# One program block for four stages of a two-layer graph network, with work of the next stage inside the last rounds

**Profiler page.** How to read it: one execution, slowest core, us unless ns; L and a number is a source line. 1 busy time by engine, 2 the same in 40 slices (tenths; PEclk the granted TensorE clock), 3 DMA queues, 4 the chain that set the end, 5 groups by cost and what they waited for, 6 DMA issues and landing times. The chain is left out here.

```text
span 1845.3 us, 48700 instructions
## 1 busy us (share of the span) xinstructions
PE 1752.3 (95%) x20864; PEld 1330.1 (72%) x20864; DVE 1508.0 (82%) x1860; ACT 1184.0 (64%) x1447; POOL 51.1 (3%) x83
## 2 busy tenths in 40 slices
PE   4999969999999999999999999978999899999998
PEld 3444439999999999999999999974444344444443
DVE  4696459999999999999999999966666677777774
ACT  2633358999989999989999999946777211111010
POOL 0012100000000000000000000000000000000000
PEclk8999989999999999999999999998999999999999
DMA  8576527455565455565552533335553544443320
GB/s 277 186 265 223 166 62 280 160 180 171 170 225 197 160 178 179 166 238 178 178 161 84 212 102 100 101 99 164 176 182 116 152 114 114 114 114 103 104 80 32
DMA packets 191042, 289.06 MB, mean 157 GB/s; under 512 B 80520, under 2 KB 113544, under 8 KB 181736
## 3 DMA queue, kind: packets, MB, share of 16 engines
q1 hardware_dynamic: 171384, 244.48, 41.8%
q0 software_dynamic: 9360, 34.87, 5.8%
q10 hardware_dynamic: 10208, 8.54, 1.5%
HBM read 219.50 MB, written 68.35 MB: 156 GB/s over the span
## 5 line engine op out<-in xcount | busy, mean ns | idle before, releaser
L948 PE MATMUL PS<-vt,mm 128*128 128x130 f16 (+1 forms) x8192 | 941.7, 221 | 0.2 <-issue 0.2
L948 PE MATMUL PS<-vt,mp 128*128 128x130 f16 (+1 forms) x8192 | 920.0, 221 | 10.8 <-issue 6.1
L809 ACT ACTIVATE stp<-srow,bias_j 128x1024 fp8e4<-128x1024 f32 x768 | 808.0, 1143 | 11.3 <-PEq L319 6.9
L948 PEld LDWEIGHTS PS<-vt,mp 128*128 128x128 fp8e4 x8192 | 709.3, 98 | 12.2 <-issue 12.2
L948 PEld LDWEIGHTS PS<-vt,mm 128*128 128x128 fp8e4 x8192 | 710.0, 98 | 0.0
L870 DVE TENSOR_TENSOR mp<-stp,region 128x1024 int32<-128x1024 int32 x256 | 312.0, 1219 | 26.2 <-PE PS L948 10.0
L876 DVE TENSOR_TENSOR mm<-mp,region 128x1024 int32<-128x1024 int32 x256 | 311.5, 1217 | 0.0
L1420 ACT ACTIVATE region<-PS 128x512 f32<-128x512 f32 x64 | 38.2, 597 | 354.6 <-PE PS L1306 354.6
L1306 PE MATMUL PS<-gt,fused 128*128 128x512 f16 x1024 | 226.2, 379 | 0.0
L854 DVE TENSOR_SCALAR stp<-srow,negd_j 128x1024 uint8<-128x1024 f32 x256 | 191.0, 746 | 4.5 <-PEq L319 4.5
L1306 PEld LDWEIGHTS PS<-gt,fused 128*128 128x128 fp8e4 x1024 | 100.2, 98 | 120.8
(11 more groups left out here) (148 smaller groups left out, 1270.3 us busy)
## 6 DMA issues: line engine op xcount, KB each, us to landing
vt<-vals_dram SPq DMA_DIRECT2D x256, 272.0 KB, 3.1
adj_in<-in_adj_dram SPq DMA_DIRECT2D x64, 1024.0 KB, 5.4
vals_dram<-parts POOLq DMA_DIRECT2D x32, 544.0 KB, 3.9
srow<-s_rows_dram SPq DMA_DIRECT2D x32, 512.0 KB, 4.1
maskT_dram<-region SPq DMA_DIRECT2D x8, 2048.0 KB, 10.6
region<-maskT_dram SPq DMA_DIRECT2D x16, 1024.0 KB, 12.1
region<-x_self_dram POOLq DMA_DIRECT2D x32, 512.0 KB, 5.0
attn_dram<-o_sb SPq DMA_DIRECT2D x32, 256.0 KB, 4.9
```

The lines of the kernel that those rows point to most:

```text
L809: last = nc.scalar.activation(stp[:, n % SRING, j, :].bitcast(FP8), srow[:, r % 2, :], ACT.Relu, bias=bias_j[:, h, t:t + 1], scale=BIG, sa ...
L948: last = nc.tensor.matmul(PS[:, k, o:o + n], branch[:, g % RING, j, q // 2 * P:(q // 2 + 1) * P].bitcast(FP8), vt[:, t, v:v + n], start=fi ...
```

**Starting point.**

| | before |
|---|---|
| median of 3 runs | 1844.74 us |
| profiled execution, its own time | 1847.22 us |
| its span in the profile | 1845.3 us |
| TensorE busy (PE) | 1752.3 us, 95% |
| VectorE busy (DVE) | 1508.0 us, 82% |
| ScalarE busy (ACT) | 1184.0 us, 64% |
| GpSimd busy (POOL) | 51.1 us, 3% |
| granted TensorE clock, mean | 0.978 of full |

**Computes.**

```python
h = relu(layernorm(x))                      # layer 0: graph attention
h = (h @ W.T).reshape(n, 8, 64)
e = leaky_relu(e_src[:, None, :] + e_dst[None, :, :], 0.2)
e = where(adj + eye > 0, e, -inf)
x = x + einsum('ijh,jhd->ihd', softmax(e, axis=1), h).reshape(n, 512)
h = relu(layernorm(x))                      # layer 1: mean over neighbours
agg = (adj > 0) @ h / max(deg, 1)
combined = concat([h @ W_self + b_self, agg @ W_nb + b_nb])
x = x + relu(combined @ W_comb + b_comb)
```

**Modification.** All four blocks become one. The body of each stage is a function that each engine calls in turn, and new waits stand between the stages.

```diff
-        with ExitStack() as ctx:            # four of these, one a stage
-            with nc.Block() as block: ...
+        with nc.Block() as block:
+            @block.sync
+            def _(sp):
+                first_sync(sp)
+                rounds_sync(sp)
+                project_sync(sp)
+                last_sync(sp)
+            @block.tensor
+            def _(pe):
+                first_tensor(pe)
+                rounds_tensor(pe)
+                project_tensor(pe)
+                last_tensor(pe)
...
```

The buffers of the stages are cut from one array (`arena`); those of the rounds lie where those of the first stage lay. The opening reads x in eight batches of four tiles (before: eight transfers, statistics by eight tiles), and builds the identity by one store of a 128x129 array and one read with stride:

```diff
-        XQ = NT // 4
+        XQ = 4
-        MA = 5
+        MA = 2
-    act.dma_start(ident_d, identf[:]).then_inc(ident_in, 16)
-    act.wait_ge(ident_in, 16)
-    act.dma_start(bass.AP(tensor=ident_d.tensor, offset=0, ap=[[P + 1, P], [1, 1]]), one[:]).then_inc(ident_in, 16)
-    act.wait_ge(ident_in, 32)
-    act.dma_start(identf[:], ident_d).then_inc(ident_in, 16)
+    sp.dma_start(ident_d, identz).then_inc(ident_in, 16)
+    load_tiles(0)
+    sp.wait_ge(ident_in, 16)
+    sp.dma_start(identf[:], bass.AP(tensor=ident_d.tensor, offset=0, ap=[[P, P], [1, P]])).then_inc(ident_in, 16)
+    sp.dma_start(Wl, W...).then_inc(w_in, 16)
...
     statistics(0)
+    coefficients(0)
     dve.wait_ge(ident_in, 32)
...
-    coefficients(0)
```

MA is the number of mask tiles packed among the transposes; the others are packed among the value products. The 18 weight pieces follow the value products, and the last NLATE are evacuated inside round 0:

```diff
-        NLATE = 3
+        NLATE = 8
     for t in range(NT):
         product(t)
-        if t < KB - MA:
-            mask_tile(MA + t)
-        for n in FUSE_AT.get(t, ()):
-            fuse(pe, n, B_F)
+        if t < 2:
+            mask_tile(MA + t)
+        elif t % 2 == 0 and t // 2 + 1 < KB - MA:
+            mask_tile(MA + t // 2 + 1)
+    pe.wait_ge(stage_ready, 2 * KB)
+    for n in range(2 * NF):
+        fuse(pe, n)
```

The projection's first chunk in the last rounds (the third block did this at its start; the loads of chunk 0 stood behind the last round's masks):

```diff
+    if r == R - 6 and g == NG - 1:                   # sync
+        sp.wait_ge(mask_out[NB - 2], 32)
+        sp.wait_ge(mm_ready, (NB - 1) * H * NG)
+        sp.wait_ge(o_out, (NB - 1) * H * 16)
+        for e in range(2):
+            load_x(sp, e, e)
+            load_attention(sp, e, e)
...
+    if r == R - 6 and g == NG - 2:                   # vector
+        degrees(dve)
+    if R - 5 <= r < R - 1 and g == NG - 2:
+        residual(dve, 0, 0, 0, r - (R - 5))
+    if r == R - 1 and g == 1:
+        variances(dve, 0)
+    if r == R - 1 and g == 4:
+        coefficients1(dve, 0, 0)
...
+    if r == R - 1 and g == 2:                        # scalar
+        root1(act, 0)
...
+    act.wait_ge(mm_ready, (R - 1) * NG + NG // 2)
+    normalise1(act, 0, 0, 0)
+    normalise1(act, 1, 0, 1)
     copy_out(R - 1)
```

The transposes of the projection go to banks 6 and 7 (before: 0 and 1), its products to banks 0 to 3. TensorE's order at the end of the projection and in a tile of the last stage (`project_tensor`, `last_tensor`):

```diff
+    pe.wait_ge(stage_ready, 2 * NT)
+    transposes(0, 0)
+    pe.wait_ge(acc_ready, (R + 1) * NBK)
...
+    pe.wait_ge(tl_ready, 3 * (TH - 1))
     multiply(BX + w, quarter(e, 0, 0, kk), B11, True)
-    multiply(BY + w, S[:, w, S1].bitcast(FP8), T1, True)
-    multiply(BX + w, S[:, w, S2].bitcast(FP8), T2, False)
     multiply(BZ + w, quarter(e, 0, 1, kk), B21, True)
+    pe.wait_ge(tl_ready, 3 * TH)
+    multiply(BX + w, S[:, w, S2].bitcast(FP8), T2, False)
+    multiply(BY + w, S[:, w, S1].bitcast(FP8), T1, True)
     multiply(BX + w, S[:, w, S3].bitcast(FP8), T3, False)
```

More of the change, by code:

```diff
@@ L36 @@
 BIG = float(2 ** 96)
+SIZE = {F32: 4, I32: 4, BF16: 2, FP16: 2, U8: 1}
 IB = 1024
@@ L230, in fuse @@
                 for c in range(FC):
-                    last = nc.tensor.matmul(bank, bwide[:, i * FC + c, :], Wc[:, c, :], start=c == 0, stop=c == FC - 1)
+                    last = nc.tensor.matmul(bank, bwide[:, i * FC + c, :], Wc[i][:, c, :], start=c == 0, stop=c == FC - 1)
             else:
@@ new lines, in build @@
+        top[0] = WORK
+        XTb = carve(NT - XT1, F)
+        parts = carve(4, H, VALW, dt=FP16)
+        WT = carve(FC, F)
+        val = carve(2, 2 * F)
+        den4 = carve(NT, H, 4, dt=FP16)
+        den = den4.rearrange("p t h (s i) -> p t h s i", s=2)
+        bpm = carve(NT, H, 2)
+        Wa = carve(FC, 2 * H)
+        a_col = carve(2, FC)
+        a_blk = carve(FC, 2 * H)
+        rstd = carve(NT)
+        nmr = carve(NT)
+        red = carve(1)
+        identz = WT[:, 0, 0:P + 1]
@@ new lines, in build @@
+        stats = bias_row[:, 0:6 * NT].rearrange("p (t c) -> p t c", c=6)
+        mv = bias_row[:, 6 * NT:8 * NT].rearrange("p (t c) -> p t c", c=2)
+        ve, sd, tmp = (bias_row[:, (8 + i) * NT:(9 + i) * NT] for i in range(3))
+        loops = carve(NT, dt=I32)
+        dmax = carve(H)
+        dall = carve(H)
+        bcol = carve(2 * FC)
+        Wl = adj_in[:, 2, :].bitcast(F32).rearrange("p (c f) -> p c f", c=FC)
+        h0 = val.rearrange("p e (s f) -> p (e s) f", s=2)
+        ds_T = parts.rearrange("p e h v -> p (e h v)").bitcast(F32)[0:2 * H, 0:N]
@@ new lines, in build, with part, val_words, first_sync @@
+        d_v = d_s[:, :, 0:H].rearrange("p t h -> p h t")
+        s_v = d_s[:, :, H:2 * H].rearrange("p t h -> p h t")
+        dall_b = dall.unsqueeze(2).to_broadcast([P, H, NT])
+        def part(t, i):
+            return parts[:, t % 4].rearrange("p h (s v) -> p (h s) v", s=2)[:, :, i * DE:i * DE + D]
+        def val_words(t):
+            return val[:, t % 2].rearrange("p (h s d) -> p (h s) d", h=H, s=2)
+        def first_sync(sp):
+            def load_tiles(b):
+                sp.dma_start(xts(b * XQ, XQ), x[b * XQ * P:(b + 1) * XQ * P, :].rearrange("(t p) f -> p t f", p=P)).then_inc(x_in[b], 16)
+            sp.wait_ge(ident_set, 2)
+            sp.dma_start(ident_d, identz).then_inc(ident_in, 16)
+            load_tiles(0)
+            sp.wait_ge(ident_in, 16)
+            sp.dma_start(identf[:], bass.AP(tensor=ident_d.tensor, offset=0, ap=[[P, P], [1, P]])).then_inc(ident_in, 16)
+            sp.dma_start(Wl, W.rearrange("(c p) f -> p c f", p=P)).then_inc(w_in, 16)
+            with nc.allow_non_contiguous_dma(reason="columns of the attention vectors"):
+                for i, a in enumerate((a_dst, a_src)):
+                    sp.dma_start(a_col[:, i], a.rearrange("h d -> (h d)").rearrange("(c p) -> p c", p=P)).then_inc(a_in, 16)
+            for b in range(1, NX):
+                load_tiles(b)
+            for n in range(2 * MA + 3):
+                if n == 2:
+                    sp.wait_ge(w_ps, 3)
+                load_half(sp, n)
+            sp.wait_ge(sT_ready, NT // SB)
+            sp.dma_start(s_rows.rearrange("b h i -> h b i"), ds_T[H:2 * H, :].rearrange("h (b i) -> h b i", b=NB)).then_inc(s_out, 16)
+            for n in range(2 * MA + 3, 2 * KB + 2):
+                load_half(sp, n)
+            sp.wait_ge(s_out, 16)
+            load_srow(sp, 0)
+            load_srow(sp, 1)
+            def load_first(g):
+                for i in range(4):
+                    sp.wait_ge(vals_out[i], 16 * (g + 1))
+                load_values(sp, 0, g)
+            def load_weights(dst, src, done):
+                sp.dma_start(dst, src.rearrange("(c p) f -> p c f", p=P)).then_inc(done, 16)
+            load_first(0)
+            load_first(1)
+            load_first(2)
+            sp.wait_ge(h_ps, W_FREE)
+            load_weights(Wp, W_self, wp_in[0])
+            load_weights(Wc[0], W_comb[0:F, :], wc_in[0])
+            sp.wait_ge(cast_done, 2 * KB)
+            load_weights(Wc[1], W_comb[F:2 * F, :], wc_in[1])
+            for g in range(3, 6):
+                load_first(g)
+            sp.wait_ge(fused_ps, FC)
+            load_weights(Wp, W_nb, wp_in[1])
+            for g in range(6, NG):
+                load_first(g)
@@ new lines, in first_scalar, with root, normalise, transposed @@
+        def first_scalar(act):
+            def root(b):
+                ts = slice(b * XQ, (b + 1) * XQ)
+                act.wait_ge(var_ready, b + 1)
+                nc.scalar.activation(sd[:, ts], ve[:, ts], ACT.Sqrt).then_inc(sd_ready, 1)
+            def normalise(t):
+                act.wait_ge(norm_ready, 6 * (t // XQ + 1))
+                if t >= 4:
+                    act.wait_ge(h0T_ps, t - 3)
+                nc.scalar.activation(h0[:, t % 4], xt(t), ACT.Relu, bias=nmr[:, t:t + 1],
+                                     scale=rstd[:, t:t + 1]).then_inc(h0_ready, 1)
+            def transposed(t):
+                act.wait_ge(h0T_ps, t + 1)
+                nc.scalar.activation(xt(t), PS[:, B_T + t % 4, :], ACT.Copy).then_inc(h0T_ready, 1)
+            def high(t):
+                if t == 0:
+                    act.wait_ge(s_out, 16)
+                if t >= 4:
+                    act.wait_ge(vals_out[t % 4], 16 * (t // 4))
+                act.wait_ge(val_ready, t + 1)
+                nc.scalar.activation(part(t, 0), val_words(t), ACT.Copy,
+                                     scale=1.0 / LSCALE).then_inc(hi_ready, 1)
+                ends = parts[:, t % 4].rearrange("p h (s v) -> p (h s) v", s=2)[:, :, D:D + DE + 1:DE]
+                last = nc.scalar.activation(ends, den[:, t].rearrange("p h s i -> p (h s) i"), ACT.Copy)
+                last.then_inc(hi_ready, 1)
+            root(0)
+            for t in range(4):
+                normalise(t)
+            root(1)
```

(167 more changed lines are left out.)

1794 lines of the change are left out of this document (783 added, 1011 removed).

**After the run.** The edit saved 2.2% of the run time.

The changed kernel takes 1803.61 us (median of 4 runs, 1802.13 to 1805.71) against 1845.05 us before: a ratio of 0.9775, 95% interval 0.9757 to 0.9792, 41.4 us less. The profiled execution is the slowest of the four.

The account below looks back on a forecast made before the run. The prediction took TensorE to bound the kernel nearly everywhere, with the gain in its waits at the opening and three seams: 9 + 14 + 16 - 2 + 5 = 42 us, so 1803 us, range 1788 to 1820.

Parts of the forecast that it names:

- the opening: Start of the kernel: fewer dependent transfers, smaller first batches and earlier coefficients cut TensorE's waits; gain 9 us.
- the first seam: First stage to rounds: weight products in one row while ScalarE and VectorE prepare round 0; about 14 us go.
- TensorE was full in both arrangements, so that moves nothing: Stage of the value products: weight products leaving it neither gain nor lose time; size nothing.
- 2 us of evacuation left: First seam, row of weight products: some 2 us of evacuation remain of the waits there.
- The second seam: Rounds to projection: preparation moves into rounds R-6 to R-1, shrinking an 18.9 us wait; gain 16 us, less 2.
- The 2 us taken back for its extra work: Last rounds: some 9 us of moved VectorE work, mostly absorbed by its lead over TensorE; costs 2 us.
- 3 us to copies: Second seam: only the copy out of the last bank and of the transposes stays, about 3 us.
- The third seam: Before the first Strassen product, 6.4 us wait: two products needing only the last small parts go first; gain 5 us.
- The rival: 32 rounds: shared arena and new order hold up VectorE and ScalarE 1.6 us each, about 1854 us; slower 0.04.

**Why the forecast of the sum held and its terms did not.**

The forecast was 1803 us and the measurement is 1803.61 us. That is closer than its steps deserve: it put 9 us on the opening, 14 on the first seam (first stage to rounds), 14 net on the second (rounds to projection) and 5 on the third (projection to last stage), and the traces show 22.5, -2.7, 21.3 (seam and rounds) and 0.9. The misses of +13.5, -16.7, +7.3 and -4.1 us cancelled, and that is luck.

**The main cause of the 41.4 us** is twofold, and each half was undone alone. Preparing the projection's first four tiles inside the last rounds cut the way from the last round product to the first projection product from 21.4 to 2.0 us; with only that preparation put back behind the rounds the kernel took 1819.18 us, 15.6 more than the change. And the opening reached the value products 22.5 us earlier; with only its old transfers put back the kernel took 1814.96 us (+11.4), with only its batches of eight tiles 1810.51 us (+6.9).

**The opening, forecast 9 us, measured 22.5 us (20 without the mask tiles that only moved).** The right place, mis-sized. TensorE's first work waits for the identity matrix, and the change builds it by fewer transfers and loads x in smaller batches. The forecast took the wait of 17.3 us at the very start and part of the next 5 us of idle time. It did not follow the two waits behind it, which are no idle time of TensorE in one piece: the attention vectors, issued behind the identity's chain, landed at 24 us and kept VectorE from the first coefficients, and ScalarE stood 10 us before a root that wanted the statistics of eight tiles. Scores that started at 42.99 us started at 24.42 us.

**The first seam, forecast 14 us, measured -2.7 us: the step that failed.** The 18 weight pieces, by which W_self and W_nb are multiplied into W_comb, were moved from between the value products into a row behind them. The forecast said that they could leave the value products, "TensorE was full in both arrangements, so that moves nothing", with 2 us of evacuation left. The waits of the old block boundary did go (9.7 and 4.7 us idle, and 2.7 us of slow clock, 17 us in all). But 18 pieces that need 37.8 us at full clock (eight of 0.43, ten of 3.44 us, from the start of one to the start of the next) took 51.6 us up to the first round product: 8.3 us idle in five waits, most of the rest a lower clock (0.53 of full from 225 to 230 us). What was left of the gain, some 3 us, went to the three mask tiles (2.4 us), two new waits for their casts (1.6 us) and a slower first product (1.7 us). The -2.7 us are themselves no sharp figure: kernels with this same code took between 172.1 and 175.0 us for the stretch, against 172.3 before, so it gained nothing and lost up to 2.7. With 16 of the 18 pieces put back among the products and only two evacuated inside round 0 the kernel took 1797.05 us, 6.6 less than the change; with the row kept and only two evacuated late it took 1801.53 us, which is not clear of the change. TensorE was full before because products stood between the pieces, which came singly or in pairs on two banks; a full engine tells nothing of how it will be when its work is sorted by kind.

**The second seam, forecast 16 - 2 us, measured 19.4 us in the seam and 1.9 us in the rounds.** The mechanism was right: transposes follow the last round product with no gap, and VectorE, at 49.53 busy in 50 us, still did not hold TensorE up. The 2 us taken back for its extra work are not shown: with that work moved behind them the rounds took 958.8 us, and 959.0 to 962.2 us in four kernels with the work in them. The seam's gain was put too low: the forecast left 3 us to copies, and took only the one wait of 18.9 us, where from the last round product to the first projection product 21.4 us became 2.0. Nor was the wait made of what it named. By VectorE's timeline before, 4.3 us of it are the last join of the rounds and 2.8 us the block boundary (2.3 of them until the last store landed), which the forecast did not name; some 11 us are the preparation; the loads held nothing up. How much is boundary was measured too: with the boundary between rounds and projection put back alone the kernel took 1813.76 us, because TensorE then waits 7.75 us for the last join, the landing of its store and the meeting of the engines. The boundary is cheap (1.5 us) when the preparation lies behind it, and dear (8.2 us) when it does not.

**The third seam, forecast 5 us, measured 0.9 us.** Two products were to go first that need little of the last parts. Their order changed, but the first of them also needs the diagonal of its mask tile corrected, and that stands in VectorE's order behind its last operation of the projection (it starts at 1406.73 us, the product at 1407.59). The wait went from 6.4 to 5.8 us. A product can start no sooner than the slowest of its inputs, and only one had been looked at. No run tried the correction earlier.

**The rival**, a loss in each of the 32 rounds by the shared array of buffers or the new order, did not come: from first to last product the rounds take 962.5 us before and 960.6 us after.

**What to carry to other kernels.**

Read a seam by what each engine still has in front of it, not by the idle time alone: moving the next stage's preparation into a stage bound by another engine won 11 of 21.4 us here with the boundary kept, and only then was the boundary worth removing (8 us more). Short pieces of work whose results must be copied out of PSUM belong between long ones; with the pieces back between the products the kernel was 6.6 us faster, part of it by the clock. And follow the opening's chain over all engines to the first long stretch of work: the old transfers cost 11.4 us, where the wait that named them grew by 6.4, and batches of eight 6.9 us.

**What was not expected of the hardware.**

Small transfers are slow, and slower behind large ones: 2 KB of vectors, in elements of four bytes, took 9.4 and 11.9 us from issue to landing behind W and at least 6 of the 8 MB of x, issued by ScalarE, and 7.2 and 7.1 us behind 1 MB of x and 1 MB of W, issued by SyncE. And starting TensorE's rounds 6.7 us earlier, with ScalarE's lead over it cut from 27.4 to 8.3 us, won nothing: with VectorE busy 391 of 400 us in the middle of the rounds, the rounds took 7.3 us more. With a lead of 11.3 us, in the kernel with the pieces back between the products, they took only 1.7 us more; why the two differ stays open.
